# A Mamba-2 block with a routed feed-forward layer: every engine's instruction sequence rewritten in another order

### Which function is being tuned?

```python
x = L0_attn_X                                            # (16, 512, 128)
mod = (_silu(L0_c) @ L0_wmod).reshape(L0_c.shape[0], 6, 1, -1)
sa, ca, ga, sb, cb, gb = (mod[:, 0], mod[:, 1], mod[:, 2], mod[:, 3], mod[:, 4], mod[:, 5])
...
h = _layernorm(x, axis=-1) * (1 + ca) + sa
x = x + ga * _L0_attn_ref(h, ...)                        # Mamba-2
h = _layernorm(x, axis=-1) * (1 + cb) + sb
x = x + gb * _L0_ffn_ref(h, ...)                         # experts
return x
# Mamba-2
zxbcdt = jnp.einsum('bld,ed->ble', X, W_in)
...
h = h * dA_t[:, :, None, None] + dtx_t[..., None] * B_t[:, None, None, :]
y = jnp.einsum('bhpn,bn->bhp', h, C_t)
...
# experts
gout = xt @ Wg.T
topv, topi = jax.lax.top_k(gout, K)                      # K = 2 of E = 8
w = jax.nn.softmax(topv, axis=-1)
...
h = jax.nn.silu(g) * v
eo = jnp.einsum('etf,ehf->eth', h, W3) + b3[:, None, :]
out = jnp.einsum('eth,te->th', eo, comb)
```

### What does the change do?

The same calls in another order on all engines.

The bodies of the functions, their waits, the buffers and the number of calls stay as they are. Only the order of the calls in the sequences of SyncE, GpSimd, ScalarE, VectorE and TensorE differs, from the start of the program to its end. The diff is cut to parts of each engine's sequence: the start of SyncE's, ScalarE's, VectorE's and TensorE's, GpSimd's start, its third and fourth pair and its end, and the end of the last pair on VectorE and TensorE. The rest has swaps of the same kind.

```diff
--- before.py
+++ after.py
@@ -385,173 +385,173 @@
             load_x(0)
             load_constants()
             load_x(1)
+            load_x(2)
             store_gates()
             load_gates(0)
-            load_x(2)
-            load_b3()
-            store_dump()
             load_gates(1)
             store_x1(0)
             reload_x(3)
+            load_b3()
+            store_x1(1)
             load_gates(2)
-            store_x1(1)
             reload_x(4)
+            load_weights(0)
             load_gates(3)
+            store_dump()
+            load_rows(0)
+            load_weights(1)
+            load_rows(1)
             store_x1(2)
-            load_rows(0)
-            load_weights(0)
             reload_x(5)
-            load_rows(1)
-            load_weights(1)
             load_rows(2)
-            load_gates(4)
             load_rows(3)
+            load_weights(2)
+            load_weights(3)
             load_rows(4)
-            load_weights(2)
+            load_weights(4)
...
 
             load_win()
             power_norm1(0)
-            clear_buffers()
             power_norm1(1)
             power_norm1(2)
+            clear_buffers()
             weight_by_dt(0, 0)
             weight_by_decay(0, 0)
...
             scatter(1, 0)
             scatter(1, 1)
             scatter(1, 2)
...
             weight_by_decay(3, 0)
             weight_by_dt(3, 1)
+            weight_by_dt(3, 2)
             weight_by_decay(3, 1)
-            scatter(1, 7)
+            weight_by_decay(3, 2)
             power_norm1(5)
-            weight_by_dt(3, 2)
-            weight_by_decay(3, 2)
+            weight_by_dt(3, 3)
             add_out(0)
             scatter(2, 0)
-            weight_by_dt(3, 3)
             scatter(2, 1)
-            add_out(1)
             scatter(2, 2)
             scatter(2, 3)
-            add_out(2)
+            add_out(1)
             second_weight(2)
             scatter(2, 4)
+            scatter(2, 5)
+            add_out(2)
             add_out(3)
             power_y(3)
-            scatter(2, 5)
+            scatter(2, 6)
+            scatter(2, 7)
             add_out(4)
-            scatter(2, 6)
             power_norm2(3)
             weight_by_dt(4, 0)
             weight_by_decay(4, 0)
             add_out(5)
             weight_by_dt(4, 1)
             weight_by_decay(4, 1)
-            scatter(2, 7)
-            add_out(6)
-            power_norm1(6)
             weight_by_dt(4, 2)
             weight_by_decay(4, 2)
+            add_out(6)
             add_out(7)
+            power_norm1(6)
+            weight_by_dt(4, 3)
             add_out(8)
             scatter(3, 0)
-            weight_by_dt(4, 3)
             scatter(3, 1)
+            scatter(3, 2)
             add_out(9)
-            scatter(3, 2)
...
             add_out(35)
             second_weight(6)
             scatter(6, 4)
+            power_norm2(7)
             add_out(36)
-            power_norm2(7)
             scatter(6, 5)
+            scatter(6, 6)
             add_out(37)
-            scatter(6, 6)
             scatter(6, 7)
             add_out(38)
+            scatter(7, 0)
             add_out(39)
-            scatter(7, 0)
+            scatter(7, 1)
             add_out(40)
-            scatter(7, 1)
+            scatter(7, 2)
             add_out(41)
-            scatter(7, 2)
             scatter(7, 3)
             add_out(42)
             second_weight(7)
...
             conv_silu(0, 0)
             conv_first(0, 3)
             softplus_exp(0)
+            conv_first(0, 4)
             normalise1(1)
-            conv_first(0, 4)
+            masked_da(0, 0)
+            conv_first(0, 5)
             conv_silu(0, 1)
-            conv_first(0, 5)
-            masked_da(0, 0)
+            conv_silu(0, 2)
             conv_first(0, 6)
-            conv_silu(0, 2)
             masked_da(0, 1)
             conv_first(0, 7)
             z_silu(0, 2)
+            masked_da(0, 2)
             z_silu(0, 3)
...
 
             moments1(0)
             constants()
+            set_pad_rows()
             shift_norm1(0)
+            moments1(1)
             gate_values()
-            moments1(1)
+            shift_norm1(1)
+            moments1(2)
             conv_taps(0, 0)
-            shift_norm1(1)
             conv_taps(0, 1)
+            conv_taps(0, 2)
             softplus_exponent(0)
-            conv_taps(0, 2)
             conv_taps(0, 3)
             softplus_rest(0)
             conv_taps(0, 4)
             conv_taps(0, 5)
             conv_taps(0, 6)
-            set_pad_rows()
+            conv_taps(0, 7)
+            keep_fade(0)
             gated_wo(0)
-            conv_taps(0, 7)
-            moments1(2)
-            keep_fade(0)
             masked_g(0)
...
             expert_hidden(33)
+            expert_out(33)
             y_chunk(7, 2)
-            expert_out(33)
+            expert_hidden(34)
+            expert_hidden(35)
+            expert_out(34)
+            y_chunk(7, 3)
+            expert_out(35)
             gated_wo(7)
-            expert_hidden(34)
-            y_chunk(7, 3)
-            expert_out(34)
-            expert_hidden(35)
-            new_tiles(6)
             mean_square(7)
-            expert_out(35)
+            residual(7)
             expert_hidden(36)
-            residual(7)
+            moments2(7)
             expert_out(36)
             expert_hidden(37)
-            moments2(7)
+            new_tiles(6)
+            shift_norm2(7)
+            expert_hidden(38)
+            expert_hidden(39)
             expert_out(37)
-            expert_hidden(38)
             expert_out(38)
-            shift_norm2(7)
-            expert_hidden(39)
+            expert_hidden(40)
             take_logits(7)
             top_two(7)
-            expert_hidden(40)
+            which_two(7)
+            rows(7)
             expert_out(39)
...
             project_in(0, 0)
             project_in(0, 1)
             project_z(0, 0)
+            project_in(0, 2)
             time_steps(0)
-            project_in(0, 2)
             project_z(0, 1)
             project_in(0, 3)
+            project_z(0, 2)
             project_in(0, 4)
+            project_z(0, 3)
             project_in(0, 5)
-            project_z(0, 2)
-            edges(0)
             project_in(0, 6)
-            project_z(0, 3)
             project_in(0, 7)
             segments(0, 0)
+            turn_norm1(1)
+            edges(0)
             segments(0, 1)
-            turn_norm1(1)
             segments(0, 2)
             segments(0, 3)
+            segments(0, 4)
...
             expert_up(34, 1)
+            expert_up(35, 0)
+            expert_turn(36)
+            expert_up(35, 1)
+            inter(7, 3)
+            expert_down(34)
             intra(7, 3)
-            inter(7, 3)
-            expert_turn(36)
             turn_y(7, 2)
-            expert_up(35, 0)
-            expert_down(34)
-            expert_up(35, 1)
             expert_up(36, 0)
+            expert_down(35)
+            turn_y(7, 3)
             expert_turn(37)
+            project_out(7)
+            expert_turn(38)
             expert_up(36, 1)
             expert_up(37, 0)
-            expert_turn(38)
-            turn_y(7, 3)
-            expert_down(35)
-            project_out(7)
+            expert_up(37, 1)
             expert_down(36)
-            expert_up(37, 1)
             expert_turn(39)
             expert_up(38, 0)
             expert_up(38, 1)
+            expert_up(39, 0)
             expert_turn(40)
             expert_down(37)
-            expert_up(39, 0)
-            expert_down(38)
             expert_up(39, 1)
             expert_up(40, 0)
+            expert_down(38)
             turn_norm2(7)
```

More of the change, by code:

```diff
@@ L689, in _ @@
             power_y(1)
+            scatter(0, 5)
             power_norm2(1)
@@ L692, in _ @@
             weight_by_decay(2, 0)
-            scatter(0, 5)
+            scatter(0, 6)
             weight_by_dt(2, 1)
-            scatter(0, 6)
             weight_by_decay(2, 1)
+            weight_by_dt(2, 2)
             scatter(0, 7)
-            power_norm1(4)
-            weight_by_dt(2, 2)
             weight_by_decay(2, 2)
             weight_by_dt(2, 3)
+            power_norm1(4)
             scatter(1, 0)
@@ L707, in _ @@
             scatter(1, 4)
-            power_y(2)
             scatter(1, 5)
             scatter(1, 6)
+            power_y(2)
+            scatter(1, 7)
             power_norm2(2)
@@ L787, in _ @@
             add_out(20)
-            scatter(4, 6)
             power_norm2(5)
             weight_by_dt(6, 0)
+            scatter(4, 6)
             weight_by_decay(6, 0)
@@ L795, in _ @@
             scatter(4, 7)
-            add_out(22)
             weight_by_dt(6, 2)
             weight_by_decay(6, 2)
+            add_out(22)
             add_out(23)
+            weight_by_dt(6, 3)
             add_out(24)
             scatter(5, 0)
```

(272 more changed lines are left out.)

852 lines of the change are left out of this document (406 added, 446 removed).

### What does the profiler show before the change?

One profiled execution on the slowest core, in us unless ns is written; L12 is line 12 of the kernel. 1 busy time (PEld: TensorE's weight loads), 2 busy tenths in 40 slices (PEclk: granted clock), 3 DMA queues, 4 the chain that ended last, 5 costly groups with the idle time before them and its releaser, 6 DMA issues. The chain is left out here.

```text
span 797.7 us, 13769 instructions
## 1 busy us (share of the span) xinstructions
PE 658.3 (83%) x3713; PEld 509.8 (64%) x3713; DVE 560.9 (70%) x1643; ACT 515.4 (65%) x1223; POOL 464.3 (58%) x366
## 2 busy tenths in 40 slices
PE   3778798699879999999999999999967736588773
PEld 2447466467657776877787788768955625466652
DVE  3848949986897998899899978989864262033331
ACT  3896886985698899799969986797523311123220
POOL 2013023327155468866885886688787677467765
PEclk9889999887789999999999999999998687599997
DMA  4020001112013374566446443746665677688863
GB/s 145 21 60 1 1 27 34 48 49 79 7 60 117 92 212 88 114 160 167 113 107 181 110 104 83 207 125 145 135 143 129 159 187 147 169 185 185 195 140 29
DMA packets 81371, 88.91 MB, mean 111 GB/s; under 512 B 7360, under 2 KB 67792, under 8 KB 81296
## 3 DMA queue, kind: packets, MB, share of 16 engines
q1 hardware_dynamic: 54624, 61.42, 27.3%
q0 software_dynamic: 26672, 26.62, 18.6%
HBM read 54.55 MB, written 33.46 MB: 110 GB/s over the span
## 5 line engine op out<-in xcount | busy, mean ns | idle before, releaser
L653 POOL DMA_INDIRECT out<-xs x100 | 162.1, 1621 | 66.7 <-issue 31.7
L623 POOL DMA_INDIRECT rows<-payload,pos x128 | 132.1, 1032 | 81.1 <-DVE pos L1922 42.1
L1730 DVE SCALAR_TENSOR_TENSOR xbc<-T,table,xbc 128x511 f32<-128x511 f32 (+2 forms) x192 | 142.3, 746 | 11.6 <-ACT xbc L978 7.0
L1981 DVE SCALAR_TENSOR_TENSOR hid<-FV,wt,sg 128x256 f32<-128x256 f32 x142 | 61.9, 477 | 67.3 <-ACT sg L1027 43.9
L1034 ACT ACTIVATE xt<-FX 128x256 f32<-128x256 f32 x71 | 27.2, 382 | 110.8 <-PE FX L2614 105.1
L2467 PE MATMUL T<-h,win 128*128 128x512 f32 x128 | 76.3, 687 | 18.0 <-DVE xbc L1730 14.8
L1027 ACT ACTIVATE sg<-FG,wt 128x256 f32<-128x256 f32 x142 | 59.5, 473 | 44.5 <-PE FG L2624 44.3
L2624 PE MATMUL FG<-xt,wt 128*128 128x256 f32 x284 | 80.6, 409 | 7.3 <-ACT sg L1027 2.8
L2637 PE MATMUL FX<-wt,hid 128*128 128x128 f32 x568 | 79.4, 285 | 1.7 <-DVE hid L1981 1.7
L2624 PE MATMUL FV<-xt,wt 128*128 128x256 f32 x284 | 79.3, 404 | 1.2 <-DVE hid L1981 1.1
L1009 ACT ACTIVATE mda<-table,da 128x128 f32<-128x128 f32 x256 | 78.1, 402 | 2.6 <-DVE da L1723 2.6
(11 more groups left out here) (223 smaller groups left out, 1413.2 us busy)
## 6 DMA issues: line engine op xcount, KB each, us to landing
wt<-in_wt SPq DMA_DIRECT2D x71, 386.0 KB, 3.8
xs<-rows SPq DMA_DIRECT2D x50, 258.0 KB, 3.9
x<-in_x SPq DMA_DIRECT2D x8, 512.0 KB, 4.3
out<-x SPq DMA_DIRECT2D x8, 512.0 KB, 3.3
rows<-pad SPq DMA_DIRECT2D x8, 258.0 KB, 4.5
rows<-payload,pos POOLq DMA_INDIRECT x128, 2.8
mda<-rows SPq DMA_DIRECT2D x7, 258.0 KB, 3.7
decay<-rows SPq DMA_DIRECT2D x7, 258.0 KB, 3.9
```

What stands on the lines that cost most here:

```text
L623: pool.indirect_dma_start(d["rows"], bass.IndirectOffsetOnAxis(ap=pos[:, k, n:n + 1], axis=0), payload[:, n, :], None).then_inc(scattered, 16)
L653: pool.indirect_dma_start(d["out"], bass.IndirectOffsetOnAxis(ap=rows_of(t)[:, c, PAY - 1:PAY].bitcast(U32), axis=0), rows_of(t)[:, c, 0:D ...
L1730: last = nc.vector.scalar_tensor_tensor(out=xbc[:, t, k, tap:L], in0=T[:, k, 0:L - tap], scalar=w, in1=xbc[:, t, k, tap:L], op0=ALU.mult, ...
L1981: last = nc.vector.scalar_tensor_tensor(out=hid[:, t % 2, f, :], in0=FV[:, f * TR:(f + 1) * TR], scalar=wt[:, t % WR, B12 + FT + f:B12 + F ...
```

### What were the times without the change?

| | before |
|---|---|
| median time | 793.94 us (3 runs, 793.0 to 796.35) |
| profiled execution | 799.52 us, span 797.7 us |
| mean granted TensorE clock | 0.92 |
| TensorE matmul busy | 658.3 us (83%) |
| VectorE busy | 560.9 us (70%) |
| ScalarE busy | 515.4 us (65%) |
| GpSimd busy | 464.3 us (58%) |
| DMA | 88.91 MB, mean 111 GB/s |

### What did the forecast say?

TensorE was taken as full from 300 to 580 us and GpSimd's scatter-add chain as ruling after about 600, with GpSimd's blocked time setting tile 36's start. Terms -5, -4, -2 and +3 summed to -8: 786 us, range 766 to 810.

### What happened to the run time?

The edit cost 1.2% of the run time.

The kernel takes 804.92 us (median of 16 runs, 798.5 to 810.07) against 794.85 us of before (16 runs): ratio 1.0121, 95% interval 1.0097 to 1.0146, slower. Each trace is one execution; those of before and after span 797.7 and 804.8 us. The traced execution of before took 799.52 us, 4.7 us more than its median, that of after 806.52, so the traces differ by less than the medians.

What follows compares the result with a forecast made beforehand.

Steps and rivals of the forecast that it cites:

- hoisting weightings over GpSimd's waits: In most pairs, one or two weightings (1 to 2 us each) moved over a GpSimd wait: -1 us in five pairs, -5.
- The last chain of adds: GpSimd's scatter-adds into `out` from tile 36 to the end: the change hardly touches them, so those 192 us stay.
- The head: Start of the kernel: the third pair's moments and the pad rows moved early, taken as -2 us.
- The last pair: Mean square, residual and moments go ahead of the tile listing, the power ahead of tile 36's add: -4 us.
- The adds that stand back to back: GpSimd's adds (2 and 3, 6 and 7) have no filler for a landing wait of 4 us: +3 us.
- The way to the other side: GpSimd's waits for last pair's positions and variance stop serial adds; bunched adds lose 4 us in several pairs: 808 us; slower 0.33.

### Why was the prediction wrong?

The prediction said 786 us and most likely faster; measured were 804.92 against 794.85 us, ratio 1.0121. The number lies inside its range of 766 to 810 us, but the time moved the other way.

- **Step that failed: that hoisting weightings over GpSimd's waits takes time off (-5 us), because GpSimd's own waiting sets when tile 36's add starts.** The two waits it went by did shrink, from 42.1 to 37.2 us for positions and from 34.8 to 15.1 us for variances (120 to 520 us). But the waiting came back elsewhere: GpSimd's weightings waited 20.2 us for TensorE instead of 1.9, and its idle time in that stretch went from 156.4 to 160.4 us. Tile 36 started at 618.37 instead of 601.72 us. Nor did the prediction give the hoisted weightings a price on VectorE, and that is where the runs show a cost.
- **What set the pace of the middle: VectorE, with TensorE behind it.** From the fourth pair's second variance (that of its second normalisation) to the seventh's, three pairs took 222.9 us before and 232.9 after. VectorE's busy time there went from 198.65 to 207.68 us with the same instructions, its idle time only from 24.3 to 25.2. TensorE's busy time stayed (216.00 and 216.74 us) and its idle time grew from 6.9 to 16.2 us. With only the shift of the second normalisation moved directly behind the moments in five pairs of the old order, VectorE waited 9.1 us for GpSimd's power in these pairs and they took 15.4 us longer.
- **The main cause, as far as the runs show it: GpSimd's weightings and powers were moved next to VectorE's instructions that read two inputs from SBUF, and those were stretched.** The gap of the two best logits took 2.39 us instead of 0.17 and ended 0.04 us after GpSimd's weighting. With the weightings and powers of these three pairs alone put back, in the new order, VectorE's busy time there fell to 200.36 us, the three pairs to 228.1 us and the ratio to 1.008. With GpSimd's whole old sequence in the new order they took 224.2 us (VectorE busy 200.14), though a load blocked the pair ahead of them and the kernel took 816.42 us. The other way round, with seven GpSimd calls moved in these three pairs of the old order, VectorE's busy time rose to 205.19 us, the three pairs to 235.9 us, 13.0 more than before, and the ratio to 1.0144; about half of these 13.0 us was idle time of VectorE, with a wait for a later power that the new order does not have.
- That two such instructions don't run side by side is what the Trainium skill says in "SBUF — State Buffer", section "SBUF: two separate sides": a VectorE instruction with two SBUF inputs and a GpSimd instruction that reads SBUF take a shared port pair in turn, each for its whole length. The traces agree: the large group with one PSUM input kept its mean (746 ns in both), while that of the gap, with both inputs in SBUF, went from 176 to 496 ns and that of the shift from 384 to 800.
- **The last chain of adds "stays".** From tile 36 to the last issue it took 180.5 us instead of 190.0, 9.5 us less. It moved in the kernel's favour, so the loss of 14.6 us at the last pair's variance ended as 7.1 us at the last issue. What shortened it was not tried by itself. With the new order on VectorE, ScalarE and TensorE this part took 175.5 to 185.1 us in the other traces, with the old order there 184.6 to 188.5, so it seems to go with that order.
- **The head, taken as -2 us,** came out at +3.3 us at the first pair's second variance. **The last pair, taken as -4 us,** gained nothing ahead of tile 36: its add started 3.6 us after the last variance instead of 1.5. **The adds that stand back to back, taken as +3 us,** were sized right as far as their waits tell: waiting for the adds before to land went from 6.9 to 10.6 us (120 to 520 us).
- **The way to the other side that the prediction named,** GpSimd blocked in front of the adds of tiles 36 and 39, gave 808 us, near the measured time by luck. It is not where the loss arose: 14.9 us stood at the seventh pair's variance, at 557.7 us, ahead of both.

What stays open: how much of the loss the stretching makes up. Undoing it in the three pairs took back 4.8 of their 10.0 us and brought the ratio from 1.0121 to 1.008, with intervals that overlap. The 0.8% left was not traced to one place. In that run VectorE still waited 11.5 us for the power in front of the shift, a wait that the old order does not have in these pairs. Whether it is what is left is not shown: with GpSimd's whole old sequence it was 10.4 us beside three pairs of 224.2 us, and putting the shift back behind other work in the new order left the three pairs at 231.9 us, since VectorE then waited 8.2 us for ScalarE's decays instead. With the old sequences of GpSimd and SyncE under the new order of the other engines, VectorE's work was low (200.09 us), but the three pairs took 232.7 us by idle time. So the new order of the other engines may cost time of its own.

### What carries over to other kernels?

Ask which engines have the least idle time per repeated stage, not which waits longest in total: here GpSimd's waiting only changed its place, while TensorE and VectorE, idle for 7 and 24 of 223 us, had little room for a delay. Look at the engine's idle time as a whole before a shorter wait is booked as a gain. When GpSimd's arithmetic is moved, look at which VectorE instruction runs at the new place, and how many SBUF inputs it has; the label "busy" hides such a stall. An order written out for all engines is one schedule: GpSimd's whole sequence put into the other schedule made the kernel 1.8 to 2.9% slower than before, so undo a few calls rather than an engine.

### What did the runs show of the hardware?

A VectorE instruction of 128x8 elements with both inputs in SBUF took 0.17 us where GpSimd did no arithmetic and up to 2.39 us beside a GpSimd power and weighting that ran back to back, and the weighting itself took 1.61 us instead of 1.03. The shift behind a power took 1.01 to 1.02 instead of 0.17 us in six of the eight pairs of the new order, where a weighting of GpSimd ran at the same time. A mixing product of 128x1024 took 2.58 instead of 1.21 us beside two weightings. The profile books such stretches as busy time of VectorE and not as waits.
